# A DLRM interaction tower: forming the pair products in 64-row column tiles, one copy per chunk, and re-shaped correction loads

## The diff under test

Forming: before, a block took two matmuls with 128-column weights against all 32 fields, of which the X copies and the own copies kept half each, and four 32-column ones. Now every block takes ten matmuls, each against 16 fields for four positions (64 moving columns): four of 64 columns for X, two of 64 for own, and four of 32 for squares and singles, the last with 16 fields too. A chunk's results fill two PSUM banks, (4 x 256 columns), and ScalarE moves them with one copy; VectorE copies none of T any more and takes over the MLP's activations. The singles' and squares' contraction becomes 16 pairs of matmuls on 64 rows each, into two banks, in place of 16 on 128 rows. Setup: pairs are numbered by row (all rotations of a field together), correction loads are shaped likewise, cross pairs have scratches of their own, and the order of stores and loads on the queue changes: the first half is stored and its loads issued before the second half's stores. GpSimd only gathers, with three buffers for embeddings; VectorE does the last correction. Loops over tiles are unrolled. Some rooms in SBUF are shared (corrS lies where the folded W0 was, so its zeroing waits for the end of the setup matmuls).

```diff
-EMB_RING = 2
...
...
+            def store_half(s, r):
+                sp.wait_ge(setup_act, act_banks(cross_bank(s, r, HALF // WPB - 1)))
+                cells, done = scratch[s], half_stored[s]
+                src = cross[:, (s * 2 + r) * HALF * C:(s * 2 + r + 1) * HALF * C].rearrange("p (w j) -> p w j", j=C)
+                o = r * QTR
+                own = src[:, o:o + QTR, :]
+                store(cells[o:o + QTR, o:o + QTR, :, :], own, done)
+                store(cells[o + QTR:o + EXT, o:o + QTR, :, :], own[:, 0:ROT, :], done)
+                store(cells[o:o + QTR, o + QTR:o + EXT, :, :], own[0:ROT * HALF, :, :], done)
+                store(scratch_x[2 * s + r], src[:, (1 - r) * QTR:(2 - r) * QTR, :], done)
...
+            def load_half(s):
+                so, sw = HALF * C, CELL * HALF * C
+                cells = scratch[s][:, :, :, :]
+                for which, step in ((0, so), (1, sw)):
+                    sp.dma_start(corrX[0:OWN, s, which, :, :].rearrange("r t j -> r (t j)"),
+                                 bass.AP(cells.tensor, step, [[so + sw, 2 * QTR], [step, ROT], [1, HALF * C]]))\
+                      .then_inc(corrX_loaded[s], 16)
+                for which, step_p, step_q in ((0, so, QTR * so), (1, QTR * so, so)):
+                    sp.dma_start(corrX[OWN:PAIRS, s, which, :, :].rearrange("r t j -> r (t j)"),
+                                 bass.AP(scratch_x[2 * s + which][:, :, :, :].tensor, 0,
+                                         [[step_p, QTR], [step_q, QTR], [1, HALF * C]])).then_inc(corrX_loaded[s], 16)
+                row = 32 * (1 - s) + s * HALF
+                sp.dma_start(corrS[row:row + HALF, :, :].rearrange("r t j -> r (t j)"),
+                             bass.AP(cells.tensor, 0, [[so + sw, 2 * QTR], [1, HALF * C]])).then_inc(corrS_loaded, 16)
             def load_quarter(g):
                 so, sw = QTR * C, EXT * QTR * C
                 cells = scratch_q[g][:, :, :, :]
                 other = (1 - g % 2) * QTR
+                for which, step in ((0, so), (1, sw)):
+                    sp.dma_start(corrO[g * QPAIRS:(g + 1) * QPAIRS, which, other:other + QTR, :].rearrange("r t j -> r (t j)"),
+                                 bass.AP(cells.tensor, step, [[so + sw, QTR], [step, ROT], [1, QTR * C]]))\
+                      .then_inc(corrO_loaded, 16)
+                row = 32 * (g // 2) + g * QTR
+                sp.dma_start(corrS[row:row + QTR, other:other + QTR, :].rearrange("r t j -> r (t j)"),
+                             bass.AP(cells.tensor, 0, [[so + sw, QTR], [1, QTR * C]])).then_inc(corrS_loaded, 16)
...
+            for r in range(2):
+                store_half(0, r)
+            store_quarters(0)
+            sp.wait_ge(corr_zero, 2)
+            sp.wait_ge(half_stored[0], 16 * STORES_HALF)
+            load_half(0)
+            for r in range(2):
+                store_half(1, r)
+            store_quarters(1)
+            for half in range(2):
+                sp.dma_start(VS[64 + 32 * half:96 + 32 * half, :, :],
+                             W0.rearrange("(f a h) c -> a f h c", a=2, h=HALF)[half]).then_inc(w0g_loaded, 16)
             for s in range(2):
+                sp.wait_ge(quarters_stored[s], 16 * STORES_QUARTER)
+            sp.wait_ge(half_stored[1], 16 * STORES_HALF)
+            load_half(1)
...
             for g in range(4):
...
                 for f in range(F):
                     pool.indirect_dma_start(
...
                         in_offset=bass.IndirectOffsetOnAxis(ap=idx[:, t, f:f + 1], axis=0),
-                    ).then_inc(gathered[t % EMB_RING][f // QTR], 16)
-                if t == 1:
-                    pool.wait_ge(squares_act, QTR // WPB)
-                    pool.wait_ge(corrX_loaded[0], 16 * LOADS_HALF)
-                    pool.wait_ge(corrO_loaded, 16 * 4 * LOADS_QUARTER)
-                    nc.gpsimd.tensor_tensor(VS[:, :, :], VS[:, :, :], corrS[:, :, :], ALU.add).then_inc(v_squares, 1)
+                    ).then_inc(gathered[t][f // QTR], 16)
...
+            def empty(t, c):
+                act.wait_ge(t_formed, t * CHUNKS + c + 1)
+                nc.scalar.copy(view(T, c * GB * Q, [[HALF * P, 4], [P, HALF], [1, GB * Q]]),
+                               view(form_ps[c % 2], 0, [[COLS, 4], [1, HALF], [HALF, GB * Q]])).then_inc(t_act, 1)
...
+            for t in range(TILES):
+                act.wait_ge(et_ready, t + 1)
+                if t > 0:
+                    act.wait_ge(t_formed, t * CHUNKS)
+                for half in range(2):
+                    spread(t, half)
+                if t == 0:
+                    for s in range(2):
+                        act.wait_ge(half_stored[s], 16 * STORES_HALF)
+                else:
+                    act.wait_ge(acc_ready, t)
+                for c in range(CHUNKS):
+                    empty(t, c)
+                if t == 0:
+                    act.wait_ge(dense_mm, 1)
...
+                for g in range(4):
+                    if t == 0 and g == 3:
+                        dve.wait_ge(setup_mm, N_SETUP)
+                        dve.wait_ge(squares_mm, QTR // WPB)
+                        nc.vector.memset(corrS[:, :, :], 0.0).then_inc(corr_zero, 1)
...
+            def correct_x(s):
+                nc.vector.tensor_tensor(v, v, corrX[:, s, 0, :, :], ALU.add).then_inc(v_x, 1)
+                dve.wait_ge(v_x, 2 * s + 1)
+                nc.vector.scalar_tensor_tensor(v, corrX[:, s, 1, :, :], keep[:, 0:1], v, ALU.mult, ALU.add).then_inc(v_x, 1)
+            def correct_own():
...
+            def correct_squares():
+                dve.wait_ge(squares_act, QTR // WPB)
+                dve.wait_ge(corrS_loaded, 16 * (2 + 4))
+                v = VS[0:OWN, :, :]
+                nc.vector.tensor_tensor(v, v, corrS[:, :, :], ALU.add).then_inc(v_squares, 1)
...
+            for t in range(TILES):
+                transpose(t)
+                for u in range(UNITS):
+                    if t > 0 or u >= 2:
+                        dve.wait_ge(t_formed, t * CHUNKS + 2 * u - 2)
+                    products(t, u)
+                    if t > 0 and u == 1:
+                        dve.wait_ge(acc_ready, t)
+                        nc.vector.tensor_copy(x[:, 0, :], acc_ps[1][:, 0:P])
+                        nc.vector.tensor_copy(x[:, 1, :], acc_ps[0][:, 0:P]).then_inc(x_ready, 1)
+                if t == 0:
+                    dve.wait_ge(keep_ready, 1)
+                    dve.wait_ge(setup_act, act_banks(N_SETUP - 1))
+                    correct_x(0)
+                    correct_x(1)
+                    correct_own()
+                    correct_squares()
+                    dve.wait_ge(mlp_loaded, 16 * MLP_LOADS)
+                else:
+                    dve.wait_ge(h1_mm, t)
...
+            def form(t, c):
+                u, half = c // 2, c // 4
+                pe.wait_ge(z_ready, t * UNITS + u + 1)
+                pe.wait_ge(e_ready, 2 * t + half + 1)
+                if t > 0 or c >= 2:
+                    pe.wait_ge(t_act, t * CHUNKS + c - 1)
+                ps = form_ps[c % 2]
+                def product(col, rows, weights, fields, i, bb):
+                    moving = view(E, bb * Q * F + fields * HALF, [[F, Q], [1, HALF]])
+                    return nc.tensor.matmul(ps[rows[0]:rows[1], col * COLS + i * Q * HALF:col * COLS + (i + 1) * Q * HALF],
+                                            weights, moving, start=True, stop=True)
+                for i in range(GB):
+                    bb = c * GB + i
+                    zb = z[:, u % 2, bb % UB, :]
                     for s in range(2):
+                        for lo in (0, OWN):
+                            product(s, (lo, lo + OWN), zb[:, s * PAIRS + lo:s * PAIRS + lo + OWN], 1 - s, i, bb)
+                    for s in range(2):
+                        product(2, (s * OWN, (s + 1) * OWN), zb[:, s * PAIRS:s * PAIRS + OWN], s, i, bb)
+                    for fields in range(2):
+                        product(3, (32 * fields, 32 * fields + F), squares[:, half, bb % HB, 0:F], fields, i, bb)
+                    for fields in range(2):
+                        last = product(3, (64 + 32 * fields, 64 + 32 * fields + F),
+                                       squares[:, half, bb % HB, F:2 * F], fields, i, bb)
+                last.then_inc(t_formed, 1)
+            def contract(t, between):
+                def slot(family, h, rows=(0, P)):
+                    return view(T, (family * HALF + h) * P, [[1, P]], rows)
+                out1, out2 = acc_ps[1][:, 0:P], acc_ps[0][:, 0:P]
+                pe.wait_ge(t_act, (t + 1) * CHUNKS)
...
                 for s in range(2):
+                    if t == 0:
                         pe.wait_ge(v_x, 2 * (s + 1))
                     for h in range(HALF):
+                        nc.tensor.matmul(out2, VX[:, s, h, :], slot(s, h), start=(s == 0 and h == 0), stop=False)
+                    if s == 0:
```

(199 more changed lines are left out.)

316 lines of the change are left out of this document (85 added, 231 removed).

## The program it belongs to

```python
e = stack([tbl_f[ids[:, f]] for f in range(32)], axis=1)      # 512 x 32 x 32
x = e; res = []
for W in (W0, W1):                                           # (32*32, 128), (32*128, 128)
    z = einsum('bhd,bmd->bhmd', e, x).reshape(b, 32 * x.shape[1], 32)
    x = einsum('bpd,pj->bjd', z, W)
    res.append(x)
out = sum(concatenate(res, axis=1), axis=-1)                 # 512 x 256
h = maximum(concatenate([out, dense], 1) @ W_top1 + b_top1, 0)
h = maximum(h @ W_top2 + b_top2, 0)
y = h @ W_top3
```

## The kernel as it stood

| | |
|---|---|
| time, median of 3 runs | 258.14 us (257.65 to 259.7) |
| profiled execution | 257.95 us, span 256.1 us |
| TensorE matmuls | 208.8 us, 82% of the span, 2332 recorded |
| ScalarE | 145.1 us, 57% |
| GpSimd | 133.4 us, 52% |
| VectorE | 121.3 us, 47% |
| chain that ended last | PE 34%, ACT 18%, DMA queue of SyncE 17%, POOL 12%, DMA 8%, issue 8% |
| bytes by hardware DMA queue | 18.03 MB |

### Its profile

One profiled execution on the slowest core, in us unless ns is written; L12 is line 12 of the kernel. 1 busy time (PEld: TensorE's weight loads), 2 busy tenths in 40 slices (PEclk: granted clock), 3 DMA queues, 4 the chain that ended last, 5 costly groups with the idle time before them and its releaser, 6 DMA issues.

```text
span 256.1 us, 5670 instructions
## 1 busy us (share of the span) xinstructions
PE 208.8 (82%) x2332; PEld 175.5 (69%) x2332; DVE 121.3 (47%) x217; ACT 145.1 (57%) x363; POOL 133.4 (52%) x133
## 2 busy tenths in 40 slices
PE   2899995486945724439998999999899999989996
PEld 2334331466935714339887999988799988879995
DVE  3782500538419115399693438285374439431001
ACT  2256673759980300007799927299982559995002
POOL 4777777777779500397777777777772000000000
PEclk9999999599795995958999999999999999999999
DMA  6979998865532245100000000000000000000000
GB/s 164 282 214 267 278 275 223 195 133 169 140 115 110 94 146 140 51 5 13 15 13 17 15 15 13 13 12 13 13 14 8 0 0 0 0 0 0 0 0 0
DMA packets 29857, 20.33 MB, mean 79 GB/s; under 512 B 4449, under 2 KB 28641, under 8 KB 29362
## 3 DMA queue, kind: packets, MB, share of 16 engines
q1 hardware_dynamic: 25746, 18.03, 24.6%
q0 software_dynamic: 4096, 2.11, 5.6%
HBM read 11.74 MB, written 8.39 MB: 79 GB/s over the span
## 4 chain that ended last, share of the span: by engine, by line
PE 34%; ACT 18%; SPq 17%; POOL 12%; DMA 8%; issue 8%; DVE 3%; DVEq 0%
POOL emb L340 12%; PE acc L677 9%; SPq L268 8%; PE pair L629 7%; ACT T L385 6%; PE acc L689 6%; DMA corrS<-cross_scratch_quarter 6%; ACT T L387 3%; ACT E L360 3%; PE acc L693 3%; SPq L296 3%; ACT T L388 3%; DVE VO L488 3%; PE acc L672 2%; SPq L291 2%
## 5 line engine op out<-in xcount | busy, mean ns | idle before, releaser
L340 POOL DMA_INDIRECT emb<-tbl_in,idx x128 | 128.8, 1006 | 41.3 <-issue 38.6
L629 PE MATMUL pair<-E,z 128*128 128x128 f32 x512 | 68.5, 290 | 13.9 <-ACT T L388 7.7
L629 PEld LDWEIGHTS pair<-E,z 128*128 128x128 f32 x512 | 62.7, 200 | 18.4 <-issue 11.3
L385 ACT COPY T<-sg 64x128 f32<-64x128 f32 x128 | 48.9, 382 | 18.4 <-PE sg L640 10.0
L518 DVE COPY T<-pair 64x256 f32<-64x256 f32 x32 | 18.9, 591 | 51.8 <-PE sg L640 37.1
L360 ACT COPY E<-ET 32x256 f32<-32x256 f32 x60 | 24.2, 403 | 31.7 <-DVE ET L496 31.1
L677 PE MATMUL acc<-T,VX 128*128 128x128 f32 x256 | 32.0, 286 | 8.5 <-DVE VX L482 8.5
L677 PEld LDWEIGHTS acc<-T,VX 128*128 128x128 f32 x256 | 30.9, 201 | 9.4 <-DVE VX L482 8.7
L640 PE MATMUL sg<-E,z 128*32 128x64 f32 x1024 | 20.2, 230 | 6.3 <-DVE T L519 5.9
L506 DVE TENSOR_TENSOR z<-ET 128x256 f32<-128x256 f32 x64 | 24.0, 417 | 0.2
L689 PE MATMUL acc<-T,VO 128*128 128x128 f32 x128 | 16.7, 294 | 8.2 <-DVE VO L488 8.2
(11 more groups left out here) (87 smaller groups left out, 190.7 us busy)
## 6 DMA issues: line engine op xcount, KB each, us to landing
cross_scratch<-T SPq DMA_DIRECT2D x8, 512.0 KB, 5.4
w<-L_rec_W_in SPq DMA_DIRECT2D x8, 256.0 KB, 5.8
emb<-tbl_in,idx POOLq DMA_INDIRECT x128, 3.3
cross_scratch<-T SPq DMA_DIRECT2D x8, 256.0 KB, 5.4
corrX<-cross_scratch SPq DMA_DIRECT2D x4, 512.0 KB
cross_scratch_quarter<-corrX SPq DMA_DIRECT2D x4, 256.0 KB, 4.2
cross_scratch_quarter<-corrX SPq DMA_DIRECT2D x8, 128.0 KB, 3.7
corrX<-cross_scratch SPq DMA_DIRECT2D x4, 256.0 KB
```

The costliest lines, as they stand in the source:

```text
L340: pool.indirect_dma_start(out=emb[:, t % EMB_RING, f * D:(f + 1) * D], out_offset=None, in_=tables[f][:, :], in_offset=bass.IndirectOffset ...
L385: last = nc.scalar.copy(*sg_copy(g, part, c, col))
L629: last = nc.tensor.matmul(pair_ps[s][c][0:PAIRS, b * Q * F:(b + 1) * Q * F], z[:, ring, bb, s * PAIRS:(s + 1) * PAIRS], E[:, ring, bb, :], ...
```

## A guess before measuring

TensorE was taken to bound the steady tiles, with the first contraction waiting for corrections before them. From 258 us, 10 less in the steady tiles and 17 less in setup gave 231 us, between 217 and 247.

## On the chip

The kernel now needs 2.6% more time.

The changed kernel takes 265.12 us (median of 4 runs, 263.82 to 266.06), the kernel before 257.89 us beside it: a ratio of 1.026, 95% interval 1.020 to 1.033. It is slower by 7.2 us; the prediction had 27 us faster.

A forecast was written before the change was run, and what follows sets the result against it.

The forecast's parts named there:

- Forming a chunk in 16 sets at 0.13 us each, 2.1 us, which takes 3.6 us off a tile: TensorE's forming in steady tiles: four side-by-side sets a block, a chunk 0.45 us less, a tile about 39 us.
- Contraction stays at 14.5 us, if its half-row matmuls run side by side: TensorE's contraction in each tile: unchanged at 14.5 us, provided the half-row matmuls run side by side.
- Copy of 1.3 to 2.0 us, hidden: The new copy of a chunk's 1024 columns: 1.3 to 2.0 us, hidden behind the next chunk.
- Last correction at about 88 us, contraction 0 over at 103, 17 us less: Setup and first tile: earlier corrections end the first contraction at about 103 us in place of 120.6.
- Sum, 258 - 10 - 17 = 231 us: Whole kernel: 258 us less 10 in three steady tiles and 17 in setup; the 8 us tail stays.
- The strongest way to a slower kernel, about 266 us: Serial contraction matmuls (3.6 us a tile), 2.6 us copies slowing forming (2 us a tile), stores winning nothing; slower: chance 0.07.
- Gathers end near 163 us and do not bind: Gathers, 1.25 us each: they end near 163 us and do not bound the kernel.

The follow-up runs named there:

- both edits: The changed kernel with a chunk's 64-column and 32-column products grouped, and the second half's stores issued ahead of the first half's loads: 233.45 us, ratio 0.904 to the kernel before.

## Afterwards

### Why the prediction was wrong

The main cause of the slower kernel is the order in which TensorE meets the matmul shapes. The changed kernel makes, for each block of four positions, six matmuls with 64-column weights and then four with 32 columns, and so changes the shape of the column tiles eight times in a chunk of four blocks. Each change costs 0.13 to 0.15 us. A chunk took 2.99 us; with the same matmuls grouped by shape, two changes, it took 2.13 us, and the kernel 246.48 us in place of 265.12: 0.86 us for six changes, 0.14 each. With every forming matmul in 64 columns and no change (a kernel whose output is not the reference's) it took 1.87 us, 0.117 for each of the 16 sets of matmuls that stand side by side. The sum closes: 16 sets at 0.117 us and eight changes at 0.14 are 3.0 us. The kernel before, whose four blocks of one shape followed four of the other, went from 42.5 to 49.5 us a tile when its products were interleaved in the same way. The Trainium skill, page "TensorEngine Tiling (Array Packing)", section "Tiling Modes", states that changing the tiling mode, not just the tile, drains TensorE; these runs agree in that every change costs time, and give the price, about 0.14 us, that the page does not. That a drain is what takes this time is the page's account; no trace here shows it apart.

Point by point:

- *Forming a chunk in 16 sets at 0.13 us each, 2.1 us, which takes 3.6 us off a tile.* Wrong, and the step that failed first. The price of a set was taken from 32 matmuls of one shape in a row and used for sets standing between others. That 64-column tiles run side by side was right (0.117 us a set). The missing term is eight changes of shape, 1.1 us a chunk, 9 us a tile. The steady tile became 45.3 us, not 39: about 19 us of the 34 us by which the forecast of 231 missed. It missed by 6.3 us and not by 9 mostly because a set cost less than 0.13 us (1.7 us a tile) and because 1.5 us a tile of waits for copies to T went away, which the forecast had kept. The signs were in the kernel before: it kept shapes together and alternated their order from chunk to chunk, and a row of 64 records of one shape says little of the price of a switch.
- *Contraction stays at 14.5 us, if its half-row matmuls run side by side.* Right. The two 64-row matmuls, to two banks, ran side by side: 16 pairs in 3.8 us, as long as the 16 full ones of the kernel before (2.0 and 1.8 us); contraction with the last MLP product between took 15.2 us in both.
- *Copy of 1.3 to 2.0 us, hidden.* Right in kind; it was 1.01 us. 641 ns for 256 columns was measured on the old pattern, with each column written 512 bytes from the last, and did not carry over; what each part of the two patterns costs was not tried.
- *Last correction at about 88 us, contraction 0 over at 103, 17 us less.* Wrong: VectorE could begin the own correction at 100.9 us, and contraction 0 was over at 119.4, 1.2 us less than before. The forecast named the second half's stores as following the first half's loads, and put no wait on it: these loads wait for a room to be zeroed, which waits for the last setup matmul at 39.7 us. The queue stood still from 30.1 to 42.0 us, the DMA engines 22% busy, and the first tile's copies, which need those stores, began at 69.8 us (before: 54.1). With the stores put ahead of that wait alone, the kernel took 254.41 us and contraction 0 was over at 109.0. That is 10 of the 16 us by which this term was off. The path itself was also wrong at its end: the last wait before contraction 0 was not for a correction but for the dense features, 3.5 us in the changed kernel and 4.4 with the stores put ahead, their load now standing behind the corrections' loads. For the other 6 us no run gives a full account. Grouping by shape took 1.7 us off the start when it was added to the stores put ahead, and nothing when it stood alone; and TensorE ran at a lower clock (0.54 of full speed from 90 to 108 us), so that the first part of contraction 0, against VX, took 8.9 us, in a steady tile 7.3.
- *Sum, 258 - 10 - 17 = 231 us.* With the grouping and the stores put ahead the kernel takes 233.45 us, close to the 231 of the sum: a steady tile of 38.5 us (39 forecast), contraction 0 over at 107.3 us (103). The terms counted were about right; two that were not counted cost 32 us.
- *The strongest way to a slower kernel, about 266 us.* It named half-row matmuls one after the other, a slow copy, and stores behind loads that win nothing. The first two did not occur. The third did: the start gained 1.2 us in place of 17. That its 266 us lies so near the 265.12 measured is luck, since its 5.6 us more a tile had the wrong reasons. Its sum comes to 265 only with forming still quicker than before; with forming 2 us a tile slower than before, as it says, it would be 275. The right rival, shape changes inside a block, was not named.
- *Gathers end near 163 us and do not bind.* They ended at 173 us and bound nothing.

What stays open: whether the row-shaped loads gain anything was not tried by itself, nor was loading the dense features early. And TensorE stood still for 4.1 us in the middle of a group of matmuls (85.6 to 89.7 us) with no wait that the profile shows; every run of the changed kernel has such stops in its first tile, 5.5 us with the shapes grouped and 10.5 us in all with both edits, where ScalarE and VectorE stood still too. The kernel before has no such stop above 1.7 us. The loops over tiles are unrolled now, and the instruction queue moved 0.44 MB in place of 0.15; that the stops come from this, or from the busy DMA engines, was not tried.

### What to carry to other kernels

When matmuls of different column-tile shapes are mixed, count the changes of shape and not only the matmuls: at 0.14 us each, here with fp32 and 64 moving columns, they cost more than the 0.12 us set between them. So group by shape over as many blocks as PSUM holds (four here), or, where the layout of the result allows it, join narrow ones into the wider tile. A price read from a long row of one kind holds for such a row. On a DMA queue in program order, look for what stands behind each wait: a store that others need must not follow a load that waits for something later, and a room that is shared to save memory can bring that wait about. When a load is moved to the end of a queue, ask what will wait for it: here the dense features became the last thing that the first contraction waited for.

### What the runs showed of the hardware

- Changing between column-tile shapes (fp32, 128 rows): 0.13 to 0.15 us a change, for 64 and 32 columns and for 128 and 32 alike. A set of two 64-column, or four 32-column, fp32 matmuls with 64 moving columns takes 0.117 to 0.13 us at full clock when sets of one shape follow each other.
- ScalarE copied 128x1024 fp32 from two PSUM banks in 1.01 us, reading every 16th column and writing runs of 16, in place of 0.64 us for 128x256 whose columns were written 512 bytes apart: 1.0 against 2.5 ns a column.
- With the DMA engines 80 to 98% busy TensorE had stops of several us with no wait in the profile: 4.1 us in the changed kernel, 7.5 us and 2.6 us in the kernel with both edits. Their cause was not isolated, nor what they cost: before contraction 0 TensorE then waited 3.5 and 5.2 us for the dense features in any case.
- At half the clock (0.50 granted, 1.2 GHz, after TensorE had idled 12.6 us) a block of forming took 1.21 us against 0.75, a factor of 1.6 and not 2. The kernels tell which part: at the same 0.50 a block all in 64-column tiles took 0.85 us, 0.21 a set in place of 0.117, and a chunk grouped by shape 3.78 us against 4.85 with eight changes, 0.18 us a change in place of 0.14. So the sets slow down by 1.8 and the changes by 1.25.
- The changed kernel formed from 52.3 to 62.0 us, TensorE busy throughout, and was granted 0.50 all the time. The one all in 64-column tiles began at 49.2 us, after 7.2 us idle, and was granted 1.00 from 52 us on. That the changes of shape keep the clock down is a guess, and after its next start, at 71.0 us, the changed kernel too was back at full clock by 76; no run isolates it.
